# Routed expert rows scattered to a table in token order, and read back by plain loads

## The chip, the cores and the metric

The kernel runs on one core of one Trainium2 chip. The metric is device time in microseconds of the whole launch; less is better. Three runs of the kernel before took 773.26, 776.89 and 774.89 us, a median of 774.89 us.

The engines: TensorE (PE, with its weight loads as PEld), VectorE (DVE), ScalarE (ACT), GpSimd (POOL) and SyncE (SP), which here only issues DMAs. POOL issues the indirect DMAs, which take a row number for each partition.

## The reference

A linear-attention block on 16 batches of 512 tokens with 128 features, then a mixture of experts on all 8192 tokens. Only the second part is touched:

```python
logits = xn @ router_w.T
topk_p, topk_i = jax.lax.top_k(softmax(logits), 2)       # 8 experts, 2 per token
rw = topk_p / topk_p.sum(-1, keepdims=True)
order = argsort(~sel, axis=1, stable=True)               # per expert: its tokens, in token order
dispatch = order[:, :1280]                               # at most 1280 tokens per expert
xg = xf[dispatch]
eout = (silu(xg @ rg) * (xg @ ru)) @ rd                  # per expert, hidden size 512
routed = zeros.at[dispatch].add(eout * w * valid)        # back to the tokens
shared = (silu(x @ sg) * (x @ su)) @ sd                  # every token, hidden size 1024
return x + layernorm(shared + routed)
```

## The kernel before

It has three stages, each a block in which every engine has its own instruction list, ordered by hand and held together by semaphores; a stage begins when all engines have ended the one before. Every fp32 product is made of three passes over a high and a low part: `high` (ACT) copies a tile to its rounded part, `low` subtracts it from the tile, and PE multiplies low by high, high by low and high by high.

**Stage one** (to about 373 us) goes through the 16 batches as a pipeline, one batch per step: `attend` for batch i, `project` for i-1, `route` for i-2, and, for batches 0 to 7, the shared expert, four hidden chunks a step. `route` finds each token's two experts (`top_experts`, `one_hot`, `chosen_experts`), PE's `ranks` counts the place of each token among those of its expert, and `write_slots` writes two slot numbers for every token. POOL's `scatter` then sends the normalised rows (`xf`, 128 floats a token) to the table `slot_x` by eight indirect DMAs a batch (L343), 128 rows each; tokens beyond an expert's 1280 are dropped by the bounds check. POOL also does the inverse square roots (`power`, L331) and one `low` in two. SP fills `slot_x` with zeros first.

**Stage two** (to about 569 us) runs the eight experts, in four pairs. An expert has 1280 slots in blocks of 512, 512 and 256 rows, and each block has four hidden chunks, which the program calls units c: a pair has 24 of them. For each unit PE makes gate and up, ACT `silu` and `high`, DVE `hidden` (the product, L1263), POOL `low` (L1235), and PE the down product three units later. DVE also does the low part of the loaded rows (`split_x`) and of the weights (`split_w`, L1248), centres rd (`centre_rd`, L97 and L99) and copies results to `y_rows` (`y_copy`, L1273). SP loads the rows of a block, stores `y_rows` to `slot_y` in slot order, and loads weights.

**Stage three** (to the end) has eight steps g. In each the shared expert of one batch of the second half (called FRESH, batch g + 8) is computed in eight chunks c, and two batches are finished: KEPT (batch g, whose shared part was made in stage one) and FRESH. To finish a batch, POOL gathers the two expert rows of each token from `slot_y` by eight indirect DMAs (L1493), DVE mixes them in (`mix_first` L1545, `mix_second` L1555), ACT sums the squares, POOL takes the powers (L1499), DVE writes the result (`final` L1569) and SP stores it. `index` (DVE, L1522) copies the slot numbers for the next gathers when the gathers before have landed. DVE does all the lows (L1534). An engine's list is in order, so a wait in `mix_first` holds back the `hidden` behind it.

`h_lo` and `h_hi` have four buffers, `hid` two: `hidden` of chunk c waits for `low` of c-2. PE computes gate and up two chunks ahead of `hidden` at most.

## Time and profile before

| | |
|---|---|
| median of the three runs | 774.89 us |
| profiled execution: span from the first to the last instruction | 776.0 us (its own time is not given apart from the span) |
| PE busy | 662.2 us (85%) |
| VectorE busy | 542.6 us (70%) |
| ScalarE busy | 453.8 us (58%) |
| GpSimd busy | 526.8 us (68%) |
| indirect scatters of stage one (L343) | 128, 136.0 us busy |
| indirect gathers of stage three (L1493) | 128, 138.2 us busy |
| mean granted TensorE clock | 0.940 of full |

The span of the profiled execution lies 1.1 us above the median of the runs and within their spread. "Idle before" is the time in which an engine had nothing to run ahead of an instruction of that line, with what ended it; "issue" means that it waited for nothing that the profile shows. Busy times of neighbours on one engine overlap a little, so that the distance between two starts is a better price than a duration: a 128x512 operation on VectorE is shown with some 0.68 us and takes 0.60 us from start to start.

### The profile page before, as it was taken

How to read it: one execution, taken by the hardware profiler on the slowest of the kernel's cores; microseconds unless marked ns; L12 is line 12 of the kernel's file. 1: busy time of each engine (PE TensorE's matmuls, PEld its weight loads, DVE VectorE, ACT ScalarE, POOL GpSimd, SP SyncE). 2: the span in 40 equal slices, each digit the busy share in tenths (PEclk: the TensorE clock that was granted, in tenths of full speed). 3: DMA queues.
4: the chain of work that ended last, by engine and by line, in shares of the span. 5: the costliest groups of instructions: out<-in, count | busy, mean ns of one | idle time of the engine just before them, and what ended most of it. 6: DMA issues, size and time to landing. Idle time of an engine off the chain costs nothing. (4 is left out here: it accounts for less than half of the span.)

```text
span 776.0 us, 13437 instructions
## 1 busy us (share of the span) xinstructions
PE 662.2 (85%) x3284; PEld 498.5 (64%) x3284; DVE 542.6 (70%) x1854; ACT 453.8 (58%) x1111; POOL 526.8 (68%) x475
## 2 busy tenths in 40 slices
PE   4678999999999999976599999999979878878851
PEld 2455666666666666654488888888868656656630
DVE  5658989999899988775355565655448586676853
ACT  3557676767676777643366666666636453545521
POOL 3526777777787788877266656656658878888763
PEclk9769999999999999999699999999989999999985
DMA  7500111111112000000321333231021232223424
GB/s 251 200 15 32 40 30 36 39 39 39 37 39 68 9 7 8 9 5 4 88 89 56 96 103 101 95 95 56 22 61 41 62 71 69 71 59 55 72 63 61
DMA packets 30250, 46.40 MB, mean 60 GB/s; under 512 B 7008, under 2 KB 15184, under 8 KB 30212
## 3 DMA queue, kind: packets, MB, share of 16 engines
q1 hardware_dynamic: 22020, 32.33, 12.5%
q0 software_dynamic: 8192, 13.63, 9.1%
q8 instruction: 15, 0.25, 0.1%
q14 instruction: 23, 0.19, 0.1%
HBM read 26.03 MB, written 23.07 MB: 63 GB/s over the span
## 5 line engine op out<-in xcount | busy, mean ns | idle before, releaser
L343 POOL DMA_INDIRECT slot_x<-a_wide,a_slot_now x128 | 136.0, 1063 | 57.5 <-issue 35.0
L1493 POOL DMA_INDIRECT routed<-slot_y,idx x128 | 138.2, 1080 | 48.0 <-issue 40.8
L1235 POOL TENSOR_TENSOR h_lo<-hid,h_hi 128x512 fp32r<-128x512 f32 (+1 forms) x96 | 110.2, 1151 | 82.0 <-ACT h_hi L1181 81.9
L1263 DVE TENSOR_TENSOR hid<-gated,bank 128x512 f32<-128x512 f32 (+1 forms) x96 | 57.3, 597 | 73.7 <-PE bank L1324 48.9
L331 POOL TENSOR_TENSOR a_rs<-a_ve,mhalf 128x4 f32<-128x4 f32 (+1 forms) x52 | 67.6, 1300 | 39.1 <-DVE a_ve L741 23.2
L1174 ACT ACTIVATE gated<-bank 128x512 f32<-128x512 f32 (+1 forms) x96 | 50.5, 526 | 63.6 <-PE bank L1324 49.5
L1627 PE MATMUL bank<-xf_hi,s_lo 128*128 (+1 forms) x128 | 56.8, 443 | 31.3 <-DVE t_hid L1528 28.6
L1441 ACT ACTIVATE t_h_hi<-t_hid 128x512 fp32r<-128x512 f32 x64 | 40.2, 628 | 62.6 <-DVE t_hid L1528 62.6
L1322 PE MATMUL bank<-xt_hi,w_lo 128*128 128x512 f32 (+1 forms) x192 | 70.8, 369 | 1.4 <-DVE xt_lo L1254 1.4
L1323 PE MATMUL bank<-xt_lo,w_hi 128*128 128x512 f32 (+1 forms) x192 | 68.6, 357 | 0.0
L1324 PE MATMUL bank<-xt_hi,w_hi 128*128 128x512 f32 (+1 forms) x192 | 68.6, 357 | 0.0
L1446 ACT ACTIVATE t_gated<-bank 128x512 f32<-128x512 f32 x64 | 37.7, 589 | 36.8 <-PE bank L1629 36.7
L877 PE MATMUL bank<-xf_hi,s_lo 128*128 (+1 forms) x128 | 55.5, 434 | 3.2 <-DVE a_wide L550 3.0
L1627 PEld LDWEIGHTS bank<-xf_hi,s_lo 128*128 128x128 f32 x128 | 26.4, 206 | 44.0 <-DVE t_hid L1528 35.8
L1629 PE MATMUL bank<-xf_hi,s_hi 128*128 (+1 forms) x128 | 53.6, 419 | 0.0
L1628 PE MATMUL bank<-xf_lo,s_hi 128*128 (+1 forms) x128 | 53.5, 418 | 0.0
L1181 ACT ACTIVATE h_hi<-hid 128x512 fp32r<-128x512 f32 (+1 forms) x96 | 53.1, 553 | 0.0
L1528 DVE TENSOR_TENSOR t_hid<-t_gated,bank 128x512 f32<-128x512 f32 x64 | 43.7, 683 | 11.9 <-PE bank L1629 7.8
L879 PE MATMUL bank<-xf_hi,s_hi 128*128 (+1 forms) x128 | 51.1, 399 | 0.0
L878 PE MATMUL bank<-xf_lo,s_hi 128*128 (+1 forms) x128 | 51.1, 399 | 0.0
L550 DVE TENSOR_TENSOR a_wide<-a_wide,bank 128x512 f32<-128x512 f32 x64 | 43.8, 684 | 1.7 <-PE bank L879 1.3
L409 ACT ACTIVATE a_wide<-bank 128x512 f32<-128x512 f32 x64 | 38.1, 595 | 10.8 <-DVE a_wide L550 7.3
(203 smaller groups left out, 1901.4 us busy)
## 6 DMA issues: line engine op xcount, KB each, us to landing
slot_x<-a_wide SPq DMA_DIRECT2D x10, 512.0 KB
res<-x SPq DMA_DIRECT2D x16, 256.0 KB, 2.7
xg<-slot_x SPq DMA_DIRECT2D x16, 256.0 KB, 2.8
slot_y<-y_rows SPq DMA_DIRECT2D x16, 256.0 KB, 2.1
out<-fin SPq DMA_DIRECT2D x16, 256.0 KB, 2.0
slot_x<-a_wide,a_slot_now POOLq DMA_INDIRECT x128
raw<-rg SPq DMA_DIRECT2D x8, 256.0 KB, 2.9
raw<-ru SPq DMA_DIRECT2D x8, 256.0 KB, 3.2
```

The costliest lines, as they stand in the source:

```text
L331: g.tensor_tensor(dst[:, 0:width], src[:, 0:width], mhalf[:, 0:width], ALU.pow).then_inc(S[done], 1)
L343: g.indirect_dma_start(out=slot_x, out_offset=bass.IndirectOffsetOnAxis(ap=slot_now[q][:, c:c + 1], axis=0), in_=tile_of(xf[q], c % J), in ...
L877: mm(dst, s_lo[:, wa:wa + P], a_hi, start=start, stop=False)
L1235: g.tensor_tensor(h_lo[c % RING][:, 0:n], hid[c % 2][:, 0:n], h_hi[c % RING][:, 0:n].bitcast(F32), ALU.subtract).then_inc(R["r_hlo"], 1)
L1263: v.tensor_tensor(hid[c % 2][:, 0:n], gated[:, 0:n], up_ps[c % 2][:, 0:n], ALU.mult).then_inc(R["r_hid"], 1)
L1322: mm(dst, w_lo[q][:, wa:wa + P], a_hi, start=start, stop=False)
L1323: mm(dst, w_hi[q][:, wa:wa + P], a_lo, start=False, stop=False)
L1324: return mm(dst, w_hi[q][:, wa:wa + P], a_hi, start=False, stop=stop)
L1493: gp.indirect_dma_start(out=tile_of(routed[w][c // J], c % J), out_offset=None, in_=slot_y, in_offset=bass.IndirectOffsetOnAxis(ap=idx[w][ ...
L1627: mm(dst, s_lo[:, wa:wa + P], a_hi, start=start, stop=False)
L1628: mm(dst, s_hi[:, wa:wa + P], a_lo, start=False, stop=False)
L1629: return mm(dst, s_hi[:, wa:wa + P], a_hi, start=False, stop=stop)
```

## The change

A row of `slot_x` grows from 128 to 131 floats: the token's number (times two) and its two experts travel with it. In stage two DVE works out from them where each result row belongs (`addresses`), and POOL scatters `y_rows` by indirect DMAs to the table `routed_y`, which is in token order, in place of SP's plain stores. Stage three reads that table by plain loads of SP. Slots that no token took carry a number past the table's end. `routed_y` is cleared during stage one, since some rows are never written. In stage two, two lows in three move from POOL to DVE (POOL keeps those with c % 3 == 2, `by_pool`); in stage three, three lows in eight (`POOLS`: c = 3, 5, 7) move from DVE to POOL. The scatters of the last two blocks of stage two stand at the head of POOL's list in stage three.

```diff
@@ tables
-    slot_x = nc.dram_tensor("slot_x", [SLOTS, H], F32, kind="Internal").ap()
-    slot_y = nc.dram_tensor("slot_y", [SLOTS + 1, H], F32, kind="Internal").ap()
+    XW = H + 3
+    EMPTY = 4.0 * B * N
+    slot_x = nc.dram_tensor("slot_x", [SLOTS, XW], F32, kind="Internal").ap()
+    routed_y = nc.dram_tensor("routed_y", [B * N * K, H], F32, kind="Internal").ap()
@@ stage one, SP
-                for n in range(FILLS - 1):
...
+                for n in range(FILLS):
+                    sp.dma_start(slot_x.rearrange("(p r) h -> p (r h)", p=P)[:, n * FILL * XW:(n + 1) * FILL * XW],
+                                 blank).then_inc(S["filled"], 16)
+                def clear(n):
+                    sp.dma_start(routed_y.rearrange("(p r) h -> p (r h)", p=P)[:, ds(n * CLEAR, CLEAR)],
+                                 zeros).then_inc(cleared, 16)
                 with sp.Fori(2, B // 2) as h:
                     for q in range(2):
                         next_x(h * 2 + q, q)
+                        clear(h * 2 + q - 4)
+                for n in range(B - 4, CLEARS):
+                    clear(n)
@@ stage one, GpSimd
-                            in_=tile_of(xf[q], c % J), in_offset=None,
+                            in_=row_of(xf[q], c % J), in_offset=None,
@@ stage one, VectorE
+                v.memset(blank, 0.0).then_inc(S["zeros_ready"], 1)
+                v.wait_ge(S["zeros_ready"], 1)
+                v.memset(rows(blank)[:, :, H], EMPTY).then_inc(S["zeros_ready"], 1)
...
-                    v.tensor_scalar(slots[:, ds(r * K * J, K * J)], slotf[:, :], float(SLOTS), None,
-                                    ALU.add).then_inc(S["slots"], 1)
...
+                def experts_in_rows(r, q):
+                    v.wait_ge(S["topi"], r + 1)
+                    i3 = topi[:, :].rearrange("p (j r) -> p j r", r=8)
+                    v.tensor_copy(rows(xf[q])[:, :, H + 1:H + 3], i3[:, :, 0:K]).then_inc(S["topf"], 1)
+                def one_hot(r, q):
+                    v.wait_ge(S["topf"], r + 1)
...
+                        v.tensor_copy(rows(xf[1 - q])[:, :, H], numbers[:, ds(n * J, J)]).then_inc(S["xf"], 1)
@@ stages two and three: the scatter of results
+        def scatter(g, m, k, js):
+            g.wait_ge(rows_ready, m * PAIR + k + 1)
+            alone(g)
+            for j in js:
+                g.indirect_dma_start(
+                    out=routed_y, out_offset=bass.IndirectOffsetOnAxis(ap=dest[k][:, j:j + 1], axis=0),
+                    in_=y_rows[k % 2][:, j * H:(j + 1) * H], in_offset=None,
+                    bounds_check=K * B * N - 1, oob_is_err=False).then_inc(y_out[k % 2], 16)
@@ stage two, SP
-                def store_y(m, k, cold):
...
-                for q in range(2):
-                    sp.wait_ge(y_out[q], 16 * E * NBLK // 2)
@@ stage two, GpSimd
+                def pair(m, first):
+                    for c in range(2 * UPE):
+                        if by_pool(c):
+                            low(m, c, not first)
+                        if c % CR == 1:
+                            scatter_half(g, m, c // CR - 3, 1, first)
+                        if c % CR == 3:
+                            scatter_half(g, m, c // CR - 2, 0, first)
@@ stage two, VectorE
+                def addresses(m, k, warm):
+                    v.wait_ge(x_in[k % 2], (m * (PAIR // 2) + k // 2) * 16 + 16)
...
+                    v.scalar_tensor_tensor(out=dest[k][:, 0:tiles], in0=row[:, :, H + 1],
+                                           scalar=expert_no[:, ds(m * 2 + k // NBLK, 1)], in1=row[:, :, H],
+                                           op0=ALU.not_equal, op1=ALU.add).then_inc(R["r_dest"], 1)
...
                         hidden(m, c, not first)
+                        if c >= 1 and not by_pool(c - 1):
+                            low(m, c - 1, not first)
@@ stage three, SP
+                def load_routed(w, g):
+                    need(sp, z_done[w], g)
+                    sp.dma_start(routed[w][:, :],
+                                 routed_y[ds(batch[w](g) * (K * N), K * N)].rearrange("(p r) h -> p (r h)", p=P))\
+                      .then_inc(routed_in[w], 16)
...
+                for q in range(2):
+                    sp.wait_ge(y_out[q], scattered_before(E // 2, q))
+                load_routed(KEPT, 0)
...
@@ stage three, GpSimd
                 def step(g, first):
-                    for w in range(2):
...
+                    if not first:
+                        powers(g)
+                    for c in POOLS:
+                        low(g, c)
+                for k in (PAIR - 2, PAIR - 1):
+                    scatter(gp, E // 2 - 1, k, range(size(k) // P))
@@ stage three, VectorE
-                        if c >= 1:
+                        if c >= 1 and c - 1 not in POOLS:
                             low(g, c - 1)
-                        elif not first:
-                            low(g - 1, CS - 1)
...
-                            index(FRESH, g)
...
-                                index(KEPT, g + 1)
```

What stands on the engines, where it matters most. GpSimd, the loop body of stage three (one step g), before:

```order
L1493 DMA routed<-slot_y,idx 128x128 x2
L1499 TENSOR_TENSOR t_rs<-t_ve,mhalf 128x8
L1493 DMA routed<-slot_y,idx 128x128 x14
L1513 REGISTER_ALU
L1513 COMPARE_AND_BRANCH
```

The same body after the change (`t_rs` are the powers, `t_h_lo` the lows of the shared expert):

```order
L1626 TENSOR_TENSOR t_rs<-t_ve,mhalf 128x8
L1629 ISA
L1631 TENSOR_TENSOR t_h_lo<-t_hid,t_h_hi 128x512
L1629 REGISTER_ALU
L70 REGISTER_ALU
L1631 TENSOR_TENSOR t_h_lo<-t_hid,t_h_hi 128x512
L1629 REGISTER_ALU
L1631 TENSOR_TENSOR t_h_lo<-t_hid,t_h_hi 128x512
```

Sixteen gathers a step are gone and three lows have come.

VectorE in the last step of stage three, from chunk 3 to chunk 5, before (`t_hid` is `hidden`, `fin` is `final`, `z` are the two mixes):

```order
L1528 TENSOR_TENSOR t_hid<-t_gated,bank 128x512
L1534 TENSOR_TENSOR t_h_lo<-t_hid,t_h_hi 128x512
L1522 COPY idx<-slots 128x8
L1569 SCALAR_TENSOR_TENSOR fin<-z,t_rs,res 128x128 x4
L1545 SCALAR_TENSOR_TENSOR z<-routed,wts,bank 128x128 x4
L1528 TENSOR_TENSOR t_hid<-t_gated,bank 128x512
L1534 TENSOR_TENSOR t_h_lo<-t_hid,t_h_hi 128x512
L1555 SCALAR_TENSOR_TENSOR z<-routed,wts,z 128x128 x4
L1528 TENSOR_TENSOR t_hid<-t_gated,bank 128x512
L1534 TENSOR_TENSOR t_h_lo<-t_hid,t_h_hi 128x512
L1569 SCALAR_TENSOR_TENSOR fin<-z,t_rs,res 128x128 x4
```

and after:

```order
L1654 TENSOR_TENSOR t_hid<-t_gated,bank 128x512
L1660 TENSOR_TENSOR t_h_lo<-t_hid,t_h_hi 128x512
L1695 SCALAR_TENSOR_TENSOR fin<-z,t_rs,res 128x128 x4
L1671 SCALAR_TENSOR_TENSOR z<-routed,wts,bank 128x128 x4
L1654 TENSOR_TENSOR t_hid<-t_gated,bank 128x512
L1681 SCALAR_TENSOR_TENSOR z<-routed,wts,z 128x128 x4
L1654 TENSOR_TENSOR t_hid<-t_gated,bank 128x512
L1660 TENSOR_TENSOR t_h_lo<-t_hid,t_h_hi 128x512
L1695 SCALAR_TENSOR_TENSOR fin<-z,t_rs,res 128x128 x4
```

The index copy and the low of chunk 3 are gone from this piece.

GpSimd in stage two, the first pair of experts, before:

```order
L1228 UNCONDITIONAL_BRANCH
L1235 TENSOR_TENSOR h_lo<-hid,h_hi 128x512 x8
L1235 TENSOR_TENSOR h_lo<-hid,h_hi 128x256 x4
L1235 TENSOR_TENSOR h_lo<-hid,h_hi 128x512 x8
L1235 TENSOR_TENSOR h_lo<-hid,h_hi 128x256 x4
```

and after:

```order
L1301 TENSOR_TENSOR h_lo<-hid,h_hi 128x512 x2
L1301 TENSOR_TENSOR h_lo<-hid,h_hi 128x256 x2
L1129 DMA routed_y<-y_rows,dest 16384x128 x4
L1301 TENSOR_TENSOR h_lo<-hid,h_hi 128x512
L1129 DMA routed_y<-y_rows,dest 16384x128 x2
L1301 TENSOR_TENSOR h_lo<-hid,h_hi 128x512
L1129 DMA routed_y<-y_rows,dest 16384x128 x3
L1301 TENSOR_TENSOR h_lo<-hid,h_hi 128x256
L1129 DMA routed_y<-y_rows,dest 16384x128
L1301 TENSOR_TENSOR h_lo<-hid,h_hi 128x256
L1129 DMA routed_y<-y_rows,dest 16384x128 x2
```

24 lows a pair have become 8, with up to four scatters between two of them.

## Rows read from the trace of the kernel before

**Rows 1.** Windows: us, then busy us and count by engine, TensorE clock, DMA share, GB/s.
```profile
220.00:260.00 40.00, 37.47 (x205) 26.20 (x204) 36.15 (x164) 28.62 (x74) 31.57 (x28) 1.00 0.13 41
460.00:500.00 40.00, 40.00 (x230) 34.70 (x229) 22.81 (x37) 27.41 (x56) 23.76 (x21) 1.00 0.29 92
620.00:660.00 40.00, 30.74 (x116) 23.07 (x116) 29.63 (x79) 18.04 (x51) 31.82 (x29) 0.91 0.31 69
...
740.00:776.00 36.00, 10.54 (x31) 6.80 (x29) 17.96 (x56) 7.81 (x31) 20.08 (x18) 0.65 0.38 64
```
**Rows 2.** Instructions by line, POOL from 568 us: busy us, mean ns, idle before.
```profile
L1493 POOL DMA_INDIRECT routed<-slot_y,idx x128 | 138.2, 1080 | 48.0 <-issue 40.8 <-DVE idx L1522 7.2
```
**Rows 3.** Waits from 600 to 725 us: waiting, awaited, us in total, times, longest.
```profile
PEld bank L1627 <- DVE t_hid L1528: 27.4, 15, 4.6
...
DVE z L1545 <- DMA routed<-slot_y,idx: 12.2, 5, 4.1
```
**Rows 4.** Timeline of POOL, two steps of the last stage: start, length in us.
```profile
666.70 1.67 POOL L1499 TENSOR_TENSOR t_rs<-t_ve,mhalf 128x8 f32<-128x8 f32 x1
...
690.51 1.68 POOL L1499 TENSOR_TENSOR t_rs<-t_ve,mhalf 128x8 f32<-128x8 f32 x1
```
**Rows 5.** Timeline of VectorE, first step of the last stage.
```profile
572.10 0.69 DVE L1528 TENSOR_TENSOR t_hid<-t_gated,bank 128x512 f32<-128x512 f32 x1 [2.83 <-PE bank L1629]
...
581.26 0.69 DVE L1528 TENSOR_TENSOR t_hid<-t_gated,bank 128x512 f32<-128x512 f32 x1 [0.80 <-PE bank L1629]
581.86 0.69 DVE L1534 TENSOR_TENSOR t_h_lo<-t_hid,t_h_hi 128x512 fp32r<-128x512 f32 x1
583.34 0.69 DVE L1528 TENSOR_TENSOR t_hid<-t_gated,bank 128x512 f32<-128x512 f32 x1 [0.80 <-PE bank L1629]
583.95 0.69 DVE L1534 TENSOR_TENSOR t_h_lo<-t_hid,t_h_hi 128x512 fp32r<-128x512 f32 x1
584.55 1.14 DVE L1545 SCALAR_TENSOR_TENSOR z<-routed,wts,shared 128x128 f32<-128x128 f32 x4
...
587.93 0.68 DVE L1528 TENSOR_TENSOR t_hid<-t_gated,bank 128x512 f32<-128x512 f32 x1
```
**Rows 6.** Instructions by line, POOL from 100 to 260 us.
```profile
L343 POOL DMA_INDIRECT slot_x<-a_wide,a_slot_now x64 | 67.9, 1061 | 29.1 <-issue 15.8 <-DVE a_slot_now L601 13.2
```
**Rows 7.** Timeline of VectorE and of POOL around 185 us; L555: ns min/median/max.
```profile
184.45 1.42 DVE L631 TENSOR_TENSOR a_oh<-a_expert_id,a_topi 128x32 bf16<-128x32 f32 x2
...
184.56 1.27 POOL L337 TENSOR_TENSOR a_h_lo<-a_wide,a_h_hi 128x512 fp32r<-128x512 f32 x1
...
L555 DVE TENSOR_TENSOR a_h_lo<-a_wide,a_h_hi x37: 662/684/693, 61.8 to 360.9; 128x512 fp32r<-128x512 f32 x37
```
**Rows 8.** Waits from 100 to 260 us.
```profile
PE bank L928 <- DVE a_mask L637: 7.2, 8, 0.9
```
**Rows 9.** Instructions by line from 381 to 561 us.
```profile
L1235 POOL TENSOR_TENSOR h_lo<-hid,h_hi 128x512 fp32r<-128x512 f32 (+1 forms) x93 | 108.0, 1165 | 80.2 <-ACT h_hi L1181 80.2
...
L1263 DVE TENSOR_TENSOR hid<-gated,bank 128x512 f32<-128x512 f32 (+1 forms) x95 | 56.9, 599 | 73.3 <-PE bank L1324 48.9 <-POOL h_lo L1235 23.6 <-ACT gated L1174 0.8
```
**Rows 10.** Timeline of POOL and of VectorE at the end of stage two.
```profile
562.45 1.52 POOL L1235 TENSOR_TENSOR h_lo<-hid,h_hi 128x256 fp32r<-128x256 f32 x2 [0.66 <-ACT h_hi L1181]
...
569.09 0.17 DVE L1522 COPY idx<-slots 128x8 uint32<-128x8 uint32 x1 [2.26 <-PEq L1069]
```
**Rows 11.** DMA issues: size, median us from issue to landing.
```profile
xg<-slot_x SPq DMA_DIRECT2D x16, 256.0 KB, 2.8
...
a_wide<-sd SPq DMA_DIRECT2D x1, 512.0 KB, 7.0
```
**Rows 12.** Timeline of VectorE, the end of the program; then ACT by line.
```profile
767.03 1.12 DVE L1545 SCALAR_TENSOR_TENSOR z<-routed,wts,bank 128x128 f32<-128x128 f32 x4 [1.44 <-DMA routed<-slot_y,idx]
...
772.22 1.14 DVE L1569 SCALAR_TENSOR_TENSOR fin<-z,t_rs,res 128x128 f32<-128x128 f32 x4 [1.27 <-POOL t_rs L1499]
...
L1461 ACT ACTIVATE t_squares<-z 128x128 f32<-128x128 f32 x64 | 18.8, 295 | 10.5 <-DVE z L1555 10.5
```

More of the change, by code:

```diff
@@ L217, in build @@
                      "ve3 rs3 res st4 mv4 ve4 rs4 ms1 ms2 xf xfT_ps xf_hi xf_lo "
-                     "lgt_ps lgt lg_ps lg top topi dl oh mask newly taken takenb rank_ps place "
-                     "placed picked slotf slot_now slots dls tanh_w wts "
+                     "lgt_ps lgt lg_ps lg top topi topf dl oh mask newly taken takenb rank_ps place "
+                     "placed picked slotf slot_now dls tanh_w wts "
                      "gate up silu hid hhi hlo_even hlo_odd down yt yr_ps yr").split()
@@ L811, in step @@
                     if route and not late:
-                        one_hot(r)
+                        experts_in_rows(r, q)
+                        one_hot(r, q)
                     if attend:
@@ L873, in transposes, with transposed_rows @@
                         o = nc.tensor.transpose(dst[:, j * P:(j + 1) * P], src[:, j * P:(j + 1) * P], ident[:, :])
+                    return o
+                def transposed_rows(dst, src):
+                    for j in range(J):
+                        o = nc.tensor.transpose(dst[:, j * P:(j + 1) * P], x_of(src, j), ident[:, :])
                     return o
@@ L1065, in _, with size, scattered_before, scatter_half @@
                 shared_rows(SHARED_1 - 1)
+        PAIR = 2 * NBLK
+        y_rows = [sb(f"y_rows{q}", [P, N]) for q in range(2)]
+        dest = [sb(f"dest{k}", [P, J], U32) for k in range(PAIR)]
+        rows_ready = sem("rows_ready")
+        y_out = [sem(f"y_out{q}") for q in range(2)]
+        def size(k):
+            return BLOCKS[k % NBLK][1]
+        def scattered_before(m, k):
+            own = [size(x) // P for x in range(PAIR) if x % 2 == k % 2]
+            return m * (16 * sum(own)) + 16 * sum(own[:k // 2])
+        def scatter(g, m, k, js):
[6 more added lines that the diff above has]
+                    bounds_check=K * B * N - 1, oob_is_err=False).then_inc(y_out[k % 2], 16)
+        def scatter_half(g, m, k, half, first):
+            js = range(half * size(k) // P // 2, (half + 1) * size(k) // P // 2)
+            if k >= 0:
+                scatter(g, m, k, js)
+            elif not first:
+                scatter(g, m - 1, PAIR + k, js)
         with ExitStack() as c2:
@@ L1077, in build @@
             w_lo = [sb2(f"w_lo{q}", [P, 3 * W], F32R) for q in range(2)]
-            xg = [sb2(f"xg{q}", [P, N]) for q in range(2)]
+            xg = [sb2(f"xg{q}", [P, J * XW]) for q in range(2)]
             xt_hi = [sb2(f"xt_hi{q}", [P, N], F32R) for q in range(2)]
@@ L1405, in build @@
             KEPT, FRESH = 0, 1
-            routed = [[sb3(f"routed{w}{k}", [P, N]) for k in range(K)] for w in range(2)]
-            idx = [sb3(f"idx{w}", [P, K * J], U32) for w in range(2)]
+            routed = [sb3(f"routed{w}", [P, J * K * H]) for w in range(2)]
+            routed_of = lambda w, j, k: routed[w][:, (j * K + k) * H:(j * K + k + 1) * H]
             z = [sb3(f"z{w}", [P, N]) for w in range(2)]
@@ L1489, in _ @@
             def _(gp):
-                def gather(w, g, cs):
-                    for c in cs:
-                        gp.indirect_dma_start(out=tile_of(routed[w][c // J], c % J), out_offset=None, in_=slot_y,
-                                              in_offset=bass.IndirectOffsetOnAxis(ap=idx[w][:, c:c + 1], axis=0),
-                                              bounds_check=SLOTS, oob_is_err=False).then_inc(gathered[w], 16)
                 def powers(n, part=slice(0, 2 * J)):
@@ L1499, in powers, with low @@
                     gp.tensor_tensor(rs[:, part], ve[:, part], mhalf[:, part], ALU.pow).then_inc(Q["t_rs"], 1)
-                def step(g, first):
-                    for w in range(2):
-                        gp.wait_ge(idx_set[w], g + 1)
-                        if not first:
-                            gp.wait_ge(z_done[w], g)
-                        alone(gp)
-                        gather(w, g, range(0, 2))
-                        if w == KEPT and not first:
-                            powers(g)
-                        gather(w, g, range(2, K * J))
+                def low(g, c):
+                    gp.wait_ge(Q["t_hhi"], g * CS + c + 1)
+                    need(gp, Q["t_down"], g * CS + c - RING + 1)
+                    gp.tensor_tensor(h_lo[c % RING][:, :], hid[c % 2][:, :], h_hi[c % RING][:, :].bitcast(F32),
+                                     ALU.subtract).then_inc(Q["t_hlo_g"], 1)
+                def step(g, first):
+                    if not first:
[4 more added lines that the diff above has]
+                    scatter(gp, E // 2 - 1, k, range(size(k) // P))
                 step(0, True)
@@ L1519, in _ @@
             def _(v):
-                def index(w, g):
-                    need(v, gathered[w], g * GATHERS)
-                    v.tensor_copy(idx[w][:, :], slots[:, ds(batch[w](g) * K * J, K * J)]).then_inc(idx_set[w], 1)
                 def hidden(g, c):
@@ L1599, in step @@
                             mix_first(KEPT, g)
-                            if not last:
-                                index(KEPT, g + 1)
                         if c == CS - 1:
                             mix_second(KEPT, g)
-                index(KEPT, 0)
                 v.memset(ve[:, :], 1.0).then_inc(Q["t_ones"], 1)
```

186 lines of the change are left out of this document (115 added, 71 removed).

## The prediction

> **What bounds the kernel now.** I read the busy windows first, then instructions by line, waits and timelines of each stage. In [rows 1] the reader sees three regimes, one for each stage. At 220 us (stage one) PE is busy 37.5 us of 40 and VectorE 36.2: both near full. At 460 us (stage two) PE is busy all 40 us, VectorE 22.8 and POOL 23.8. At 620 us (stage three) PE has fallen to 30.7, its granted clock to 0.91, while POOL has 31.8. By line POOL does little there but gathers [rows 2]: 138.2 us busy, with 40.8 us of "issue" gaps between them, so one costs 1.08 + 0.32 = 1.40 us. PE waits for `t_hid` of VectorE, up to 4.6 us at a time, and VectorE for the gathered rows [rows 3]. The period of a step is read from the powers, one per step: 690.51 - 666.70 = 23.8 us [rows 4]. Sixteen gathers at 1.40 us and one power of 1.67 us are 24.1 us: POOL sets the step.
>
> What would a step take without the gathers? The first step, whose rows were not yet late, shows it [rows 5]: chunk follows chunk by 583.34 - 581.26 = 2.08 us, each `hidden` waiting for PE. Eight chunks are 16.6 us, and four transposes some 0.4 us, from the difference between the first step (587.93 - 572.10 = 15.8 us, with three chunks still without a down product, 3 x 0.7 us less, and some 0.6 us of slow clock and lateness) and eight chunks. I take 17.1 us.
>
> **Stage three, what goes and what is late next.** The 128 gathers and 16 index copies go, and 16 loads of 512 KB on SP come. A load is issued when the mix before it is done, and its rows are wanted about seven chunks later, 14 us; a 512 KB load beside others landed in 7.0 us, a 256 KB one in 2.8 us [rows 11]. They are hidden; uncovered, each would cost VectorE at most its landing.
>
> VectorE is next to PE. From start to start a 128x512 operation takes 0.60 us (581.26 to 581.86) and four mixes about 1.05 us [rows 5]. A step has 8 `hidden`, 5 lows and six groups of four: 4.8 + 3.0 + 6.3 + 0.25 for variances = 14.4 us, against 17.1 for PE. But three lows on POOL now run beside mixes and finals with two SBUF inputs each. [Rows 7] shows what that can cost: two small `one_hot` operations took 1.42 us and ended at 185.87, just as POOL's low (184.56 + 1.27 = 185.83) ended; the VectorE operation was held until the POOL one was done. ACT does the next chunk's `silu` before `high`, so the lows of chunks 3, 5 and 7 come ready some 2.08 + 0.6 us after their `hidden`, where finals and mixes stand. Bounds: without any hold 17.1 us; with three full holds 14.4 + 3 x 1.3 = 18.3, and 0.9 us for waits in order, 19.2. PE's two chunks in advance cover part of the lateness, so I take 17.9, nearer to the PE row.
> The Trainium skill ("GPSIMD Engine Reference", Specifications) says the same of the ports: GpSimd shares its SBUF interfaces with VectorE and contends with VectorE instructions of two SBUF inputs. It sets no length; taken for every low it gives the upper bound, 19.2, and it speaks against moving lows to POOL.
>
> **The start of stage three.** Before, POOL ended at 562.45 + 1.52 = 564.0 and the stage began at 569.09, after the last stores [rows 10]. Those stores no longer hold it, but POOL has four scatters behind its last low: 564.0 + 4 x 1.33 = 569.3. So the start moves by +0.2 us, and the first `hidden` from 572.1 to 572.3. POOL's six further scatters (8 us) end at 577.3, when the low of chunk 3 comes ready at about 578, and the rows land by 584, when the first mix is due (584.55). Nothing is lost by a small margin.
>
> **The end.** Last `hidden` = 572.3 + 15.8 (first step) + 6 x 17.9 + 15.8 (seven chunks of 2.08, transposes, 0.8 of lateness) = 711.3. Behind it: 0.6 `hidden`, 0.6 low, 1.05 mix, 1.0 hold, 1.3 for four squares, 0.2 variance, 1.8 power and 1.1 final [rows 4, 12], some 8 us to the last `mix_first`, and from there 776.0 - 767.03 = 9.0 as before [rows 12]. The stage ends at 728.3.
>
> **Stage two.** POOL keeps 16 lows of 512 and 16 of 256 columns; by line all 93 averaged 1165 ns [rows 9], so 32 cost about 32 us. It gets 74 scatters. A scatter to `slot_x` takes 1.06 us [rows 6] and some 0.3 of gap, as a gather does: 101 us. Together 133 of 188 us. VectorE gets 48 lows at 0.60 and 16 at 0.33 = 34 us and 24 small address operations at 0.1, so 22.8 of 40 becomes about 30.5 [rows 1]. PE stays at 40 of 40, its cover two chunks ahead. VectorE's 23.6 us of waits for POOL's lows [rows 9] mostly go. Between two POOL lows stand up to four scatters, 5.3 us, and the low 1.3: 6.6 us against three chunks of 2.08 = 6.2. The next interval has two scatters, so this is caught up. The cost is between 0 (PE fully covered) and 1 us for each of the 32 POOL lows; I take 1 us in all, the covered case, since PE was covered through every POOL low before.
>
> **Stage one.** Per step VectorE gets the copy of experts (0.11, in the chain to `mask`), the copy of numbers (0.09) and loses the second slot write (0.07). PE already waits for `mask`, 7.2 us in eight steps [rows 8], and POOL for the slots, 13.2 us [rows 6]; nothing covers this. The three prices are estimates: each is a small VectorE operation, shown with 0.17 us where one stands [rows 10], of which neighbours overlap a part. 16 x 0.17 = 2.7 us. Two iotas and a memset at the start: 0.3. The table rows grow by 2.3% and 16 clears of 512 KB come on SP's queue: DMA share there is 0.13 [rows 1], and 8.4 MB over 13 steps is under a fifth more; 0.5 us. Sum 3.5; bounds 1 and 10, the latter if rows of 524 bytes or the clears cost a third of a microsecond a scatter, past POOL's slack (31.57 busy of 40 [rows 1], 2 us a step of gaps, 2.2 free).
>
> **Sum.** 728.3 + 3.5 + 1 = 732.8 of span. The span before lay 1.1 above the median of the runs, so 731.7: 732 us, 43 us (5.5%) less.
>
> **The rivals.**
> 1. No hold: POOL's lows fall where VectorE reads PSUM. For it: 37 lows of VectorE in stage one, two SBUF inputs each, took 662 to 693 ns, never held [rows 7]; there POOL's own lows stood elsewhere in the step. Against it: the held `one_hot` in the same rows. 17.1 a step: 7 x 0.8 less, 726 us.
> 2. Full hold: 19.2 a step, and VectorE bounds the stage. For it: [rows 7]; against it: a `hidden` that is late by less than the two chunks that PE is ahead doesn't reach PE. 7 x 1.3 more, 741 us.
> 3. Stage two loses its cover: a POOL low behind scatters or a VectorE low behind a POOL one holds `hidden`, and PE is no longer at 40. For it: 6.6 against 6.2 us above. Against it: VectorE has a quarter of its time free. 32 x 1 us: 763 us.
> 4. Slower than before. The row of 131 floats costs POOL two descriptors in place of one in stage one. A scatter of 128 rows takes 1.06 us; with twice as many 2.1. A step's eight add 8.5 us, of which 2.2 are free: 6.3 x 14 steps + 8.5 for the last batch = 97 us, 829 us in all. It decides from (43 + 14 x 2.2) / 120 = 0.6 us more for each scatter. For it: no trace here has a row that isn't 512 bytes. Against it: the row stays one contiguous run.
> That the gathers go but the loads bind instead would need 14 us a load; nothing in [rows 11] comes near.
>
> **How the numbers follow.** Forecast 0.46, rival 1 0.18, rival 2 0.16, rival 3 (or as much in stage one) 0.17, rival 4 0.03. The range 721 to 751 takes in rivals 1 and 2 with the bounds of stage one, and leaves out rivals 3 and 4. No change within 0.5% (4 us, about what a measurement of this kernel can tell) has 0.01, slower by more 0.03, faster 0.96.
>
> **What would show it.** Right: stage three has a power every 17 to 19 us, PE at 37 or more of 40, and granted clock 1.00; no waits for routed rows; POOL under 10 us a step. Stage two at 40 of 40 for PE, with VectorE near 30; stage one's steps 0.1 to 0.3 us longer than 20.0; scatters of both kinds at 1.0 to 1.1 us. Wrong: PE under 38 of 40 in stage two (rival 3), VectorE mixes of 2 us beside POOL lows in most steps (rival 2), scatters in stage one above 1.4 us (rival 4).

## The result and the profile after

The changed kernel takes 739.4 us, the median of four runs (737.8 to 740.9), against 775.3 us before: the ratio is 0.954, 95% interval 0.952 to 0.956. The forecast was 732 us, with a range of 721 to 751. The profiled execution took 740.9 us; its span is 738.8 us, where the working of the forecast came to 732.8. So 6 us of the span are to be found; the rest of the difference between 732 and 739.4 comes from how the forecast went from the span to the time of a launch.

The windows, with the columns of [rows 1]:

```profile
220.00:260.00 40.00, 36.23 (x200) 25.34 (x199) 35.18 (x164) 27.31 (x66) 29.99 (x28) 1.00 0.33 117
460.00:500.00 40.00, 40.00 (x221) 34.17 (x220) 32.82 (x57) 26.78 (x55) 27.54 (x24) 1.00 0.25 78
620.00:660.00 40.00, 39.60 (x175) 31.45 (x174) 35.72 (x85) 27.50 (x80) 13.53 (x9) 1.00 0.25 91
```

The three lines are windows in stages one, two and three. In stage three PE went from 30.7 to 39.6 of 40 us and its granted clock from 0.91 to 1.00; in stage two it stayed at 40 of 40 while VectorE rose from 22.8 to 32.8. The power comes once a step, and two of them stood 23.8 us apart in [rows 4]. In POOL's timeline of stage three they are:

```profile
640.18 1.64 POOL L1626 TENSOR_TENSOR t_rs<-t_ve,mhalf 128x8 f32<-128x8 f32 x1 [3.31 <-DVE t_ve L1688]
...
657.82 1.64 POOL L1626 TENSOR_TENSOR t_rs<-t_ve,mhalf 128x8 f32<-128x8 f32 x1 [3.31 <-DVE t_ve L1688]
```

A step takes 17.64 us. The scatters and the table's loads, from the page (by line, then DMA issues), which answer to [rows 2, 6, 11]:

```profile
L368 POOL DMA_INDIRECT slot_x<-a_wide,a_slot_now x128 | 134.3, 1049 | 61.4 <-issue 36.6
L1129 POOL DMA_INDIRECT routed_y<-y_rows,dest x80 | 90.9, 1136 | 27.0 <-issue 25.9
...
routed<-routed_y SPq DMA_DIRECT2D x16, 512.0 KB, 3.5
```

Rows of 524 bytes cost no more than rows of 512 (1049 against 1061 ns); those of stage two took 1136 ns in the mean. No load is waited for in stage three. The place where the time was lost lies between stages two and three. The timeline of all engines but PE's repeats, which answers to [rows 10]:

```profile
570.03 0.71 POOL L1301 TENSOR_TENSOR h_lo<-hid,h_hi 128x256 fp32r<-128x256 f32 x1 [1.90 <-ACT h_hi L1247]
570.91 0.99 POOL L1129 DMA_INDIRECT routed_y<-y_rows,dest  x1 [0.16 <-issue]
...
572.74 0.41 PE L1456 MATMUL bank<-ident,y_t 128*128 128x128 f32 x2 [0.88 <-DVE y_rows L1367]
...
574.76 0.97 POOL L1129 DMA_INDIRECT routed_y<-y_rows,dest  x1 [0.30 <-issue]
577.09 0.42 DVE L1367 COPY y_rows<-bank 128x256 f32<-128x256 f32 x1 [4.49 <-DMA routed_y<-y_rows,dest]
...
582.12 0.77 PE L1744 MATMUL bank<-xf_hi,s_lo 128*128 128x512 f32 x1 [8.98 <-PEq L1141]
```

PE's last two transposes of stage two begin at 572.74 and its first product of stage three at 582.12: 9.38 us, against 3.13 before, in PE's timeline:

```profile
565.96 0.41 PE L1357 MATMUL bank<-ident,y_t 128*128 128x128 f32 x2 [0.88 <-DVE y_rows L1273]
569.09 0.77 PE L1627 MATMUL bank<-xf_hi,s_lo 128*128 128x512 f32 x1 [2.72 <-PEq L1069]
```

Two things stand there after the change. VectorE's last copy waits 4.49 us, since it writes the buffer of rows that block 3's four scatters still read. And L1141 is the end of the stage's block of code, where every engine drains and waits for the others. The instructions of that line: engine, ns min/median/max, first and last start:

```profile
L1141 ACTq DRAIN  x1: 396/396/396, 572.0 to 572.0; - x1
L1141 POOLq DRAIN  x1: 9327/9327/9327, 572.5 to 572.5; - x1
L1141 PEldq DRAIN  x1: 438/438/438, 572.8 to 572.8; - x1
L1141 DVEq DRAIN  x1: 439/439/439, 577.1 to 577.1; - x1
```

The record of POOL's drain begins while POOL still works on its last scatters. It ends at 572.5 + 9.33 = 581.8, which is 6.1 us behind the end of the last one (574.76 + 0.97), and all engines wait for it. In the kernel before the same drain took 706 ns, nearly all of it beside POOL's last low.

### The profile page after: what moved, and what is told of

It reads as the page before. It is cut to its first block and busy times, and to the rows that moved or that the text cites. A ratio compares the mean times of both kernels' runs of the same rounds, so it can differ in the third digit from the quotient of the medians.

```text
span 738.8 us, 13588 instructions
## 1 busy us (share of the span) xinstructions
PE 650.0 (88%) x3284; PEld 493.3 (67%) x3284; DVE 579.8 (78%) x1920; ACT 453.6 (61%) x1111; POOL 433.0 (59%) x389
## 5 line engine op out<-in xcount | busy, mean ns | idle before, releaser
L368 POOL DMA_INDIRECT slot_x<-a_wide,a_slot_now x128 | 134.3, 1049 | 61.4 <-issue 36.6
L1129 POOL DMA_INDIRECT routed_y<-y_rows,dest x80 | 90.9, 1136 | 27.0 <-issue 25.9
L1631 POOL TENSOR_TENSOR t_h_lo<-t_hid,t_h_hi 128x512 fp32r<-128x512 f32 x24 | 33.7, 1403 | 67.9 <-ACT t_h_hi L1575 67.9
L1301 POOL TENSOR_TENSOR h_lo<-hid,h_hi 128x512 fp32r<-128x512 f32 (+1 forms) x32 | 32.7, 1020 | 64.7 <-ACT h_hi L1247 64.3
L1744 PE MATMUL bank<-xf_hi,s_lo 128*128 (+1 forms) x128 | 52.3, 409 | 9.0 <-PEq L1141 9.0
L918 PE MATMUL bank<-xf_hi,s_lo 128*128 (+1 forms) x128 | 55.5, 434 | 3.3 <-DVE a_wide L580 3.1
L1745 PE MATMUL bank<-xf_lo,s_hi 128*128 (+1 forms) x128 | 51.5, 403 | 0.0
L1746 PE MATMUL bank<-xf_hi,s_hi 128*128 (+1 forms) x128 | 51.1, 399 | 0.0
L919 PE MATMUL bank<-xf_lo,s_hi 128*128 (+1 forms) x128 | 50.8, 397 | 0.0
L920 PE MATMUL bank<-xf_hi,s_hi 128*128 (+1 forms) x128 | 50.8, 397 | 0.0
```

Of the source, the lines that this page charges most:

```text
L368: g.indirect_dma_start(out=slot_x, out_offset=bass.IndirectOffsetOnAxis(ap=slot_now[q][:, c:c + 1], axis=0), in_=row_of(xf[q], c % J), in_ ...
L918: mm(dst, s_lo[:, wa:wa + P], a_hi, start=start, stop=False)
L1129: g.indirect_dma_start(out=routed_y, out_offset=bass.IndirectOffsetOnAxis(ap=dest[k][:, j:j + 1], axis=0), in_=y_rows[k % 2][:, j * H:(j + ...
L1744: mm(dst, s_lo[:, wa:wa + P], a_hi, start=start, stop=False)
L1745: mm(dst, s_hi[:, wa:wa + P], a_lo, start=False, stop=False)
L1746: return mm(dst, s_hi[:, wa:wa + P], a_hi, start=False, stop=stop)
```

## The experiments

Each ratio is to the kernel before, run beside it on the same chip. "Gap" is the time from the start of the last two transposes to the first product of stage three, in the profile.

**1. Is it the gathers?** The kernel before with eight gathers a step:

```
-            GATHERS = 16 * K * J
+            GATHERS = 16 * J
-                        gather(w, g, range(2, K * J))
+                        gather(w, g, range(2, J))
```

> The kernel before, with only the first expert's rows gathered, eight gathers a step in place of sixteen; it leaves out the second expert's rows and uses the first's in their place. The forecast had it that POOL's gathers set stage three's step (16 x 1.40 + 1.67 = 24.1 us) and PE would set it at 17.1 to 17.9 without. With eight, POOL has 8 x 1.40 + 1.67 = 12.9 us: the step falls to PE's 17.5 and the run to 775.5 - 7 x 6.2 = 732 (728 to 736). Rival (something other than the gathers' number, such as landing times, holds the step): 750 or more.

725.6 us, ratio 0.935 (0.933 to 0.938). POOL's timeline:

```profile
661.85 1.67 POOL L1499 TENSOR_TENSOR t_rs<-t_ve,mhalf 128x8 f32<-128x8 f32 x1
679.26 1.67 POOL L1499 TENSOR_TENSOR t_rs<-t_ve,mhalf 128x8 f32<-128x8 f32 x1
```

The step is 17.41 us, with PE busy 39.9 of 40 us from 660 to 700: the gathers' number (and with it their bytes, which are halved too) set the step, and below that PE sets it. Gathers that POOL can finish within a step are as good as none. This kernel leaves out the second expert's rows; it is 6 us below the forecast of 732 since the gain counts for nearly eight steps, the tail's among them, and not for seven.

**2. Does the drain wait for transfers?** POOL waits for the landing of block 3 and multiplies a few numbers, at the end of stage two:

```
                 scatter_half(g, E // 2 - 1, PAIR - 3, 1, False)
+                g.wait_ge(y_out[1], scattered_before(E // 2 - 1, 5))
+                g.tensor_tensor(tiny[:, :], mhalf[:, 0:J], mhalf[:, 0:J], ALU.mult)
```

> The kernel after, and at the end of stage two POOL waits until the four scatters of block 3 have landed, and then does one multiply of 128x4 elements, before the block of code ends. Theory 1: POOL's drain took 9.3 us because indirect transfers were still under way when it began; at the end of stage one, behind landed scatters and a power, it took 1.7 us. Landed at 577.1, plus 0.3 for the multiply and 1.7 for the drain: stage three starts near 579.3 in place of 582.1, and the run takes 736.5 (735.5 to 738). Theory 2: what comes after the last indirect transfer is a fixed delay of POOL, whatever it does meanwhile (4.8 us past the landing): the start stays at 582, 739.4 +/- 1. Rival 3: the drain counts from its own beginning: it takes 9 us again, from 577.4, the stage starts at 586.5, 744.

740.8 us, 0.956 (0.954 to 0.959). The multiply ended at 574.60, with all landed, and the drain at 580.7, again 6.1 us later; the gap was 10.9 us. Theory 1 fell, and theory 2 held only in part: the delay is the same 6.1 us, but it moved with POOL's last instruction, not with its last transfer.

**3. Block 3's scatters in stage three, and the last rows in a free buffer:**

```
+        y_last = raw
...
+                        if last and c == 2 * UPE - 1:
+                            continue
...
-                scatter_half(g, E // 2 - 1, PAIR - 3, 1, False)
+                pair(E // 2 - 1, False, True)
```

> The kernel after, but block 3's four scatters of the last pair go to the head of stage three (4 + 3 scatters, the low of chunk 3, 3 scatters, the other lows), and the rows of the last block stand in a free buffer, so that VectorE's last copy waits for no transfer. POOL's last indirect transfer of stage two is then some 10 us before its end. Theory 1 (scatters close before the end cost the drain and the copy's wait): first matmul of stage three at 573 to 574.5, 8 us earlier than 582.1. The ten scatters then end near 574 + 13 + 1.3 = 588 and land at 590, the loads at 594, and the first mix is due 12.5 us after the start, at 586.5: it is late by up to 8 us, of which PE's two chunks ahead cover 4. Net 4 less: 735 (731 to 738). Rival (the 10.9 us between the stages have another cause, such as the code of stage three): start stays at 580 or later, 739 to 742.

738.1 us, 0.954 (0.950 to 0.957). The gap fell to 4.1 us (567.39 to 571.49), but the drain took nearly as long: POOL's last low ended at 565.40 and the drain at 571.2, 5.8 us later, now beside other work. What was won was lost again in VectorE's timeline:

```profile
592.40 1.14 DVE L1681 SCALAR_TENSOR_TENSOR z<-routed,wts,shared 128x128 f32<-128x128 f32 x4 [5.57 <-DMA routed<-routed_y]
...
594.65 2.17 DVE L1691 SCALAR_TENSOR_TENSOR z<-routed,wts,z 128x128 f32<-128x128 f32 x4
```

The first mix waited 5.6 us for rows whose scatters had moved behind the start; PE lost 2.6 us by it and, behind that, its clock for a while: from 594 to 597 us the granted clock was 0.50, the lower of its two levels, and the products took 0.63 us each in place of 0.39.

**4. A power and a wait for every landing**, as at the end of stage one, where the drain is short:

```
+                g.tensor_tensor(tiny[:, :], wts[:, 0:2 * J], mhalf[:, 0:2 * J], ALU.pow)
+                g.wait_ge(y_out[0], scattered_before(E // 2 - 1, 4))
+                g.wait_ge(y_out[1], scattered_before(E // 2 - 1, 5))
```

> The kernel after; at the end of stage two POOL does a power of 128x8 and then waits for the landing of all its scatters, as it does at the end of stage one, where its drain ended 1.4 us behind the power. Waiting for block 3's landings with a multiply behind it left the drain at 6.1 us behind POOL's last instruction. Theory 1 (what the sequence of the last instructions is decides; a wait for every landing and a power makes the drain short): drain under 2 us, start of stage three near 579.5 less what the profile's stage two ends earlier, i.e. under 8.5 us behind the last four transposes. Theory 2 (stage two's drain has a fixed 6.1 us behind POOL's last instruction, whatever that is): with the power 1.65 us later, 12.5 us from the transposes to stage three's first matmul.

742.0 us (one run); the power ended at 576.48, the drain at 582.6: 6.1 us again. Theory 2: neither the kind of the last instruction nor the waits make this drain short.

**5. A late multiply without a transfer near it**, on the kernel of 3:

```
+                g.wait_ge(rows_ready, (E // 2) * PAIR)
+                g.tensor_tensor(tiny[:, :], wts[:, 0:J], mhalf[:, 0:J], ALU.mult)
```

> The kernel with block 3's scatters in stage three and the last block's rows in a free buffer, where POOL's last scatter of stage two ended at 562.9 and its drain at 571.2; now POOL also waits for the last rows (568.3 there) and then does one multiply of 128x4. Theory A (6.1 us counted from POOL's last instruction): drain ends 6 us behind the multiply, stage three starts about 9 us behind the last four transposes (there 5.6). Theory B (counted from the last transfer, 8.3 us, or from its landing): the drain ends where it did, 5.6 us behind the transposes.

740.6 us (one run). The multiply ended at 570.98 and the drain at 576.8: 5.8 us. Theory A: it counts from POOL's last instruction, however old the transfers are.

**6. One scatter in stage two of the kernel before:**

```
+                g.indirect_dma_start(
+                    out=spare, out_offset=bass.IndirectOffsetOnAxis(ap=slots[:, 0:1], axis=0),
+                    in_=ident[:, :], in_offset=None,
```

> The kernel before, with one indirect transfer added in stage two: POOL scatters 128 rows of 512 bytes into a table that nobody reads, behind the lows of the first pair, some 140 us before the stage ends. There POOL's drain took 0.7 us. Theory A (one indirect transfer in the stage is enough for the 6 us): drain 5.8 to 6.5 us behind the last low, stage three starts at some 570 in place of 569.1. Theory B (many, or recent ones, are needed): drain still under 1 us and no change.

777.3 us (one run). The rows of the drain of the kernel before, and of this one:

```profile
L1069 POOLq DRAIN  x1: 706/706/706, 563.3 to 563.3; - x1
```

```profile
L1070 POOLq DRAIN  x1: 806/806/806, 562.8 to 562.8; - x1
```

From the end of POOL's last low the drain took 0.07 us before and 0.17 here. One transfer is not enough for 6 us. But experiments 3 and 5, with 70 scatters in the stage, had 5.8 us where those with 74 had 6.1, so the transfers are counted here:

| indirect transfers since the drain before | drain behind POOL's last instruction | where |
|---|---|---|
| 0 | 0.07 us | before, stage two |
| 1 | 0.17 | experiment 6 |
| 6 | 0.57 | after, stage three |
| 10 | 0.9 | experiment 3, stage three |
| 64 | 5.3 | experiment 1, stage three |
| 70 | 5.8 | experiments 3 and 5 |
| 74 | 6.1 | after, experiments 2 and 4 |
| 128 | 1.4 | stage one of before and after, stage three of before |

Up to 74 this is some 0.08 us that stands without any, and 0.082 us for each transfer. The row of experiment 1, whose transfers are gathers and not scatters, fits as well (0.08 + 64 x 0.082 = 5.3); POOL's last instruction there ended at 720.12:

```profile
L1395 POOLq DRAIN  x1: 6353/6353/6353, 719.1 to 719.1; - x1
```

The rows with 128 don't fit: 1.4 us is what 16 transfers would cost at this price, and why 128 cost no more stays open. Every transfer here has 128 row numbers, so whether the price is one for a transfer or for a row isn't shown either.

**7. Many drains.** If the work is left over by each transfer, it can be done earlier:

```
                         if c % CR == 1:
                             scatter_half(g, m, c // CR - 3, 1, first)
+                            g.drain()
                         if c % CR == 3:
                             scatter_half(g, m, c // CR - 2, 0, first)
+                            g.drain()
```

> The kernel after, and in stage two POOL drains behind each group of one or two scatters. Behind POOL's last instruction the drain that closes a block of code took, by the number of indirect transfers since the drain before: none 0.03 us, 1: 0.18, 6: 0.52, 10: 0.86, 64: 5.33, 70: 5.77, 74: 6.1 us, i.e. 0.082 us for each (but 128: 1.4 us). Theory A (each indirect transfer leaves 0.082 us of work that a drain must do, whenever it comes): the extra drains take 0.1 to 0.2 us each in POOL's idle time, the last one has 2 transfers behind it and takes 0.2; VectorE's copy of the last rows, which waits for the landing of block 3, then ends last, and stage three starts some 6.7 us behind the last four transposes in place of 10.9: 735 (734 to 737). Theory B (6.1 us belong to the end of this block, and the match of the numbers is chance): 10.9 us stay, 739.4 or, with the drains' own time, 741. Rival C: a drain in the middle stops POOL long enough (over 0.5 us each) to make the lows late for PE: 745.

786.7 us, ratio 1.016 (1.013 to 1.019): 1.6% slower than before the change. The end of stage two behaves as theory A has it: with two scatters left the drain ended 1.37 us behind the last (624.75 to 626.12), not 6.1. But rival C holds too: a drain behind a fresh scatter waits until it has landed. In this run a scatter lands 1.26 us behind its end (the median of 80), and most of these drains end 1.31 to 1.40 us behind it. POOL's timeline:

```profile
469.73 0.97 POOL L1129 DMA_INDIRECT routed_y<-y_rows,dest  x1 [0.30 <-issue]
472.98 0.97 POOL L1129 DMA_INDIRECT routed_y<-y_rows,dest  x1 [2.28 <-issue]
```

2.28 us to the next scatter in place of 0.30. Of the 48 drains 43 stand behind a fresh scatter (the first pair has none yet for the other five), and POOL's next instruction came 1.5 to 3.8 us behind it at each. The lows came late: VectorE waited 44.0 us for them between 420 and 600 us, up to 6.5 at a time, and PE was busy 31.5 of 40 at 460.

**8. The first combination:** these drains with the last rows in a free buffer, and the last low of each pair and all lows of stage three on VectorE.

> The kernel after with what the runs so far point to: the drains of stage two in small pieces; the last block's rows in a free buffer, so that the last copy doesn't wait for block 3's landing; the last low of each pair on VectorE, so that POOL starts the last four scatters sooner; all lows of stage three on VectorE. If the 0.082 us law holds: POOL ends stage two some 4.2 us behind the last four transposes with a drain of 0.4, so stage three starts 5 us behind them in place of 10.9 (5.9 less); the step is 17.26 in place of 17.63 and stage three 2.8 us shorter; the rows of batch 0 are loaded at start + 0.8 + 6 x 1.28 + 2.2 + 3.5 = 14.2, against the first mix at 12.5, which PE's lead covers. 739.4 - 5.9 - 2.8 = 730.7 (729 to 733). If not: 736.5.

781.9 us, 1.009 (1.006 to 1.011), far from the 730.7 expected. It carries the drains of 7 and their cost; the other edits take back 5 us of it.

**9. The lows of stage three on VectorE:**

```
-            POOLS = (3, 5, 7)
+            POOLS = ()
```

> The kernel after, but all eight lows of a stage-three step are on VectorE; POOL has only the powers. No hold is left. VectorE gets 3 x 0.60 - what the holds cost it: 14.4 + 1.8 = 16.2 us a step. Theory 1 (holds add to the step, as the forecast had it, 0.8 a step): the step falls from 17.6 to 17.1, 7 x 0.5 less: 736. Theory 2 (the step is PE's alone, 17.5 with 39.6 of 40 busy, and the holds never reach PE): 739.4 +/- 1, with periods of 17.5 still. Rival: VectorE at 16.2 and more is late behind its mixes and finals, and the step grows by up to 1 us: 746.

735.5 us, 0.950 (0.947 to 0.953): theory 1, the holds add to the step. The powers stand 17.26 us apart (669.89, 687.15) and the window shows PE at 40.00:

```profile
640.00:680.00 40.00, 40.00 (x177) 32.06 (x176) 38.31 (x100) 27.39 (x79) 3.27 (x2) 1.00 0.26 93
```

**10. All lows of stage two on VectorE:**

```
-            by_pool = lambda c: c % 3 == 2
+            by_pool = lambda c: False
```

> The kernel after, but all lows of stage two are on VectorE, and POOL has only the scatters. VectorE gets 16 x 0.60 + 16 x 0.33 = 15 us in 188: 31.6 of 40 becomes 34.8. Theory 1 (PE is fully covered in stage two, so the POOL lows behind scatters cost nothing but at the ends): stage two's length is the same within 1 us, and POOL's last low no longer stands before the last four scatters, which end 1.3 us earlier: 738 (737 to 740). Theory 2 (POOL lows behind scatters cost PE the 1.6 us that stage two lost beyond its slow clock): 736. Rival: VectorE's in-order queue at 35 of 40 is late for hidden: 742 to 745.

738.4 us, 0.952 (0.948 to 0.955): theory 1 in its place, though a difference of 1 us from 739.4 is less than the intervals tell. PE was at 40 of 40 as before, with VectorE at 33.8, and the gap was 8.5 us, 0.9 less, as POOL's last scatters came earlier.

**11. Twice the clears of stage one:**

```
-                    sp.dma_start(routed_y.rearrange("(p r) h -> p (r h)", p=P)[:, ds(n * CLEAR, CLEAR)],
+                    for table in (routed_y, spare):
+                        sp.dma_start(table.rearrange("(p r) h -> p (r h)", p=P)[:, ds(n * CLEAR, CLEAR)],
```

> The kernel after with twice the clears: each of the sixteen 512 KB clears of stage one is followed by another of the same size into a table that nobody reads. The forecast gave the clears and the wider rows 0.5 us of stage one's 3.5. Theory 1 (the clears are hidden, DMA share 0.13 to 0.20 in stage one): 739.4 + 0.5, within 1 us. Rival (they hold up the loads of x or the scatters): 16 more cost what the first 16 did, up to 3 us: 742.

740.2 us, 0.955 (0.953 to 0.957): theory 1 within what can be measured. From 160 to 200 us the DMA share was 0.26, against 0.20 in the kernel after and 0.12 before, and the steps there took 20.2 us as in the kernel after: the clears don't lengthen them.

**12. The combination with eight drains** behind lows, where the transfers have landed:

```
+                        if c in (8, 20):
+                            g.drain()
```

> The kernel with all lows of stage three and the last low of each pair on VectorE and the last rows in a free buffer, but with two drains a pair in place of twelve, each behind a low (chunks 8 and 20) that only one scatter follows before the next low. Forty-eight drains behind fresh scatters each waited 1.35 us for the landing and cost POOL's next start 2.3 to 2.9 us; that made the lows late and cost 45 us. Theory A (a drain costs 0.082 us for each transfer since the last one, and at least until the transfers have landed): these eight have 10 transfers behind them, landed long ago, 0.86 us each, in an interval with 3.6 us free: PE stays at 40 of 40 in stage two. At the end 5 transfers are left, the drain waits only for the landing, 1.35 us, and stage three starts 5 us behind the last four transposes, not 10.9. 739.4 - 5.9 - 2.8 (no lows of POOL in stage three) = 730.7 (729 to 733). Theory B (any drain among scatters costs POOL 2 us and the lows are late behind it): 8 x 1 to 2 us more, 739 to 746. Theory C (the 6 us come back at the end, because they belong to that block's end): 736.5.

732.0 us, 0.944 (0.942 to 0.946): below the kernel after (0.952 to 0.956), by some 7 us. POOL's drains in the middle, the last of them alone, and at the end of stage two, where five transfers were left:

```profile
L1315 POOLq DRAIN  x1: 1948/1948/1948, 563.5 to 563.5; - x1
...
L1145 POOLq DRAIN  x1: 5250/5250/5250, 568.8 to 568.8; - x1
```

The first begins beside a low that ends at 563.79 + 0.75 = 564.54, and ends 0.9 us behind it, at 565.5, with ten transfers to account for. The second ends at 574.1, 1.5 us behind the last scatter (572.57). The gap is 4.5 us (569.89 to 574.36), and PE stays at 40 of 40 in stage two. Theory A. Stage three is 1.9 us shorter as well (154.8 from its first product in place of 156.7), mostly by the lows on VectorE (in experiment 9, which has them alone, it is 153.9).

## Why the prediction was nearly right

The span came out 6.0 us above the working, and most of that is one step, the start of stage three; the shorter stage three and the stages ahead of it nearly cancel.

**The gathers set the step: right.** 23.8 us became 17.64, and halving their number alone gave 17.41 (experiment 1). PE at 39.6 of 40 and no waits for routed rows are as forecast. Rivals 1 to 4 are all out by the steps below.

**Holds, 0.8 us a step: the mechanism is right, the size was half.** Step 17.9 forecast, 17.64 measured, and 17.26 with no low on POOL (experiment 9): the holds cost 0.38 us, and the step without them is 0.16 us more than the 17.1 I had read. In VectorE's timeline the two mixes of the chunks in question, beside POOL's low of the same moment:

```profile
646.14 1.13 DVE L1681 SCALAR_TENSOR_TENSOR z<-routed,wts,z 128x128 f32<-128x128 f32 x4
...
650.04 1.58 DVE L1671 SCALAR_TENSOR_TENSOR z<-routed,wts,shared 128x128 f32<-128x128 f32 x4
...
652.75 2.17 DVE L1681 SCALAR_TENSOR_TENSOR z<-routed,wts,z 128x128 f32<-128x128 f32 x4
```

```profile
644.71 1.30 POOL L1631 TENSOR_TENSOR t_h_lo<-t_hid,t_h_hi 128x512 fp32r<-128x512 f32 x1 [2.90 <-ACT t_h_hi L1575]
648.99 1.71 POOL L1631 TENSOR_TENSOR t_h_lo<-t_hid,t_h_hi 128x512 fp32r<-128x512 f32 x1 [2.97 <-ACT t_h_hi L1575]
653.17 1.34 POOL L1631 TENSOR_TENSOR t_h_lo<-t_hid,t_h_hi 128x512 fp32r<-128x512 f32 x1 [2.48 <-ACT t_h_hi L1575]
```

The same four operations take 1.13 us alone and 2.17 beside the low at 653.17; the low at 648.99 stretched to 1.71, so both sides can wait. Instruction by instruction, the third of the four mixes began at 653.28 and ended at 654.66, 0.15 us behind the end of the low (654.51); its neighbours took 0.34. That is 1.5 us a step on VectorE, of which all but 0.38 was hidden by PE's lead and VectorE's own idle time. One of the three lows, at 644.71, cost nothing: the mix beside it reads `bank` in PSUM and took its 1.12 us. So the sign that the forecast gave for rival 2, mixes of 2 us in most steps, came true, and rival 2's step of 19.2 us did not. The Trainium skill ("GPSIMD Engine Reference", Specifications) names VectorE instructions with two SBUF inputs as those that contend with GpSimd; this trace agrees, with 2.17 and 1.58 us for the mixes of two SBUF inputs and 1.12 for the one of PSUM.

**The start of stage three, +0.2 us: this step failed.** It put the end of POOL's last scatter at 569.3 and let the stage begin there. Measured: the gap grew by 6.25 us. I had left out that POOL's drain stands behind that scatter and takes 0.082 us for each indirect transfer of the stage, and that the last copy would wait for block 3's landing, its buffer being the same. The copy alone would have let the stage begin near 578 (an estimate: VectorE's drain ended at 577.5, and the stage begins 0.3 us behind the last drain); POOL's drain made it 582.1. Experiments 2 to 5 took the other readings away, and experiment 12 took away 4.9 of the 6.25 us.

**Stage three from its start:** 159.0 us forecast, 156.7 measured, of it the last hidden to the end 17.0 as in the forecast (721.84 to 738.8). Of the 2.3 us, seven steps that are 0.26 us shorter make 1.8.

**Stage two, +1 us, and its cover: mostly right.** PE stayed at 40 of 40, so rival 3 is out; experiment 10 shows that it makes no difference that can be measured which engine does the lows. From its first product to the last two transposes the stage took 190.1 us against 187.2, 1.9 more than forecast. PE's clock was low at the start for twelve products of 512 columns against seven, some 0.2 us each, 1.0 us; other profiles of kernels with the same stage had seven, and took 189.0 or 189.1 (experiments 3, 5 and 9). The rest, 1.85 us, or 0.85 more than forecast, stays open. PE's waits don't hold it (0.69 us before, 0.76 after, all at the stage's end), and it has no one place: in experiment 12 the stage falls behind that of the kernel before by 0.4 us within its first 200 matmuls, 0.8 within 500 and 1.6 within 1000, in steps of some 15 ns.

**Stage one, +3.5 us: right in sum, wrong in parts.** Its first product of stage two came 3.9 us later, at 382.65. From the sixth to the last of POOL's twenty powers of 128x8 were 283.5, 282.9 and 283.0 us in three kernels with the old stage one, and 285.1 to 287.7 in ten with the new: 2.9 more in the mean. But a steady step grew by 0.1 us (20.2 to 20.25 against, mostly, 20.1 to 20.15), not 0.17, and by experiment 11 the clears have no part in it. One step alone takes 21.2 us, the one behind the last five clears, which SP issues in a row (POOL's timeline):

```profile
249.58 1.64 POOL L356 TENSOR_TENSOR a_rs<-a_ve,mhalf 128x8 f32<-128x8 f32 x1
270.80 1.70 POOL L356 TENSOR_TENSOR a_rs<-a_ve,mhalf 128x8 f32<-128x8 f32 x1
291.05 1.70 POOL L356 TENSOR_TENSOR a_rs<-a_ve,mhalf 128x8 f32<-128x8 f32 x1
```

VectorE's timeline shows what holds it. The normalised rows of the next batch go to the buffer from which the scatters still read:

```profile
249.66 1.12 DVE L861 TENSOR_SCALAR a_wide<-res,a_mv,a_rs 128x128 f32 x4 [1.01 <-DMA slot_x<-a_wide,a_slot_now]
```

No such wait stands in the kernel before. In the eleven profiles with the new stage one it is 0.57 to 1.53 us, in this step alone. In six of them the step is 20.2 us and this wait. In the other five, with the longest waits, it is another 0.6 to 1.0 us longer, 22.2 to 22.7: behind the wait PE's granted clock fell to 0.50 for 3.4 us. From 230 to 250 us the DMA share was 0.57 against 0.22 before, so the five clears in a row are the likely reason for the late landing. That is argued and not shown: they weren't tried apart, and twice the clears gave a wait of 1.48 us, within the spread. Rival 4 is out: 1049 ns a scatter.

**From the span to the time, -1.1 us: too low.** The forecast took 1.1 us off, since the span before (776.0) lay that much above the median of the runs. But a run of the kernel before takes 1.9 us more than its own span (776.34 against 774.4 in one of them), so the execution profiled before had taken some 778 us (an estimate), and was itself 3 us slower than the median. The span after lies 0.6 under the median. This makes 1.7 of the 7.7 us between 731.7 and 739.4; the span makes the other 6.0.

## What to carry to other kernels

Before indirect transfers are moved into a stage, look at how it ends: POOL's drain comes behind its last instruction, costs by the number of transfers since the last drain (up to 74 in these runs), and every engine waits for it. Let POOL finish early, put a drain or two in the middle where the transfers have landed and the engine would be idle, and never one right behind a transfer. And when a buffer's readers change from a queue that has slack to one that runs to the end, look at who writes the buffer next.

## What the hardware showed beside that

- A drain of POOL costs 0.082 us for each indirect transfer of 128 rows since the one before (0.17 us at 1, 5.3 at 64, 6.1 at 74), and it ends no sooner than some 1.3 us behind a last scatter, when that has landed. With 128 it took 1.4 us; the runs don't say why.
- POOL and VectorE can slow each other by a whole microsecond over one pair of operations (2.17 us in place of 1.13), yet only a quarter of what they lost (0.38 of 1.5 us a step) reached PE, which is two chunks ahead.
